# Message passing kernel: two last groups of four gathered tiles, own rows inside the loop, and every twelfth group with two picked tiles

**Trace summary.** One profiled execution on the slowest core, in us unless ns is written; L12 is line 12 of the kernel. 1 busy time (PEld: TensorE's weight loads), 2 busy tenths in 40 slices (PEclk: granted clock), 3 DMA queues, 4 the chain that ended last, 5 costly groups with the idle time before them and its releaser, 6 DMA issues.

```text
span 943.2 us, 30743 instructions
## 1 busy us (share of the span) xinstructions
PE 837.5 (89%) x12742; PEld 717.7 (76%) x12742; DVE 783.6 (83%) x1151; ACT 345.5 (37%) x407; POOL 691.3 (73%) x717
## 2 busy tenths in 40 slices
PE   4689899899999899999899899999899999999975
PEld 3578777788787777788787787788787788788764
DVE  7888888788888888888888888888888888888844
ACT  3533333333333333333333333333333333333333
POOL 3877777777777777777777777777777777777743
PEclk9889999999999999999999999999999999999987
DMA  6422222222222222222222222222222222222202
GB/s 162 115 61 71 66 68 66 67 68 68 70 69 68 66 68 67 68 67 69 67 69 67 68 68 68 65 69 71 66 68 68 66 68 69 67 70 69 62 21 69
DMA packets 66417, 65.97 MB, mean 70 GB/s; under 512 B 29996, under 2 KB 54690, under 8 KB 66244
## 3 DMA queue, kind: packets, MB, share of 16 engines
q0 software_dynamic: 22112, 45.33, 17.4%
q1 hardware_dynamic: 43436, 17.90, 7.4%
q10 hardware_dynamic: 696, 0.26, 0.1%
HBM read 60.17 MB, written 3.27 MB: 67 GB/s over the span
## 4 chain that ended last, share of the span: by engine, by line
POOL 69%; issue 23%; DVE 3%; PE 2%; ACT 1%; DMA 1%; SPq 0%; DVEq 0%; POOLq 0%
POOL ring L273 68%; PE ps L698 1%; DVE norm L387 1%; DMA last_i<-src_last 1%; DVE ps L507 1%; ACT t_middle L351 0%; PE ps L790 0%; DVE u_sb L630 0%; PE ps L689 0%; SPq L201 0%; POOL norm L189 0%; DVE stats L393 0%; DMA ring<-proj,src_sb 0%; DVE ps L502 0%; ACT t_high L349 0%
## 5 line engine op out<-in xcount | busy, mean ns | idle before, releaser
L273 POOL DMA_INDIRECT ring<-proj,src_sb x691 | 662.4, 959 | 210.5 <-issue 210.5
L678 PEld LDWEIGHTS ps<-p_parts,hot_t 128*128 128x128 bf16 x8625 | 493.1, 98 | 23.8 <-issue 0.9
L678 PE MATMUL ps<-p_parts,hot_t 128*128 128x128 bf16 x8625 | 502.2, 219 | 0.0
L689 PE MATMUL ps<-ring,ident 128*128 128x512 f32 x462 | 181.6, 516 | 67.2 <-DMA ring<-proj,src_sb 66.9
L453 DVE TENSOR_TENSOR hot_t<-ps,node_of 128x3200 bf16<-128x3200 int16 x114 | 207.9, 1824 | 3.9
L342 ACT ACTIVATE low_sb<-ps 128x896 f32<-128x896 f32 x116 | 105.8, 912 | 282.5 <-PE ps L689 282.5
L511 DVE TENSOR_TENSOR t_low<-ps,t_middle 128x896 bf16<-128x896 f32 x116 | 125.9, 1085 | 83.6 <-ACT t_middle L351 83.6
L689 PEld LDWEIGHTS ps<-ring,ident 128*128 128x128 f32 x462 | 79.1, 191 | 141.7 <-DMA ring<-proj,src_sb 80.8
L502 DVE TENSOR_TENSOR ps<-ps,low_sb 128x896 f32<-128x896 f32 x116 | 126.5, 1091 | 47.9 <-ACT low_sb L342 30.2
L349 ACT CAST t_high<-ps 128x896 bf16<-128x896 f32 x116 | 104.4, 900 | 146.1 <-DVE ps L502 144.9
L351 ACT CAST t_middle<-ps 128x896 bf16<-128x896 f32 x116 | 104.4, 900 | 134.7 <-DVE ps L507 134.7
(11 more groups left out here) (59 smaller groups left out, 305.9 us busy)
## 6 DMA issues: line engine op xcount, KB each, us to landing
ring<-proj,src_sb POOLq DMA_INDIRECT x691
e_raw<-edge_rows SPq DMA_DIRECT2D x116, 63.0 KB
src_all<-src_narrow SPq DMA_DIRECT2D x115, 32.0 KB
proj<-p_sb SPq DMA_DIRECT2D x5, 320.0 KB, 3.4
out<-norm SPq DMA_DIRECT2D x6, 256.0 KB
x_sb<-x SPq DMA_DIRECT2D x4, 320.0 KB, 4.5
w_raw<-w1b_rows SPq DMA_DIRECT2D x1, 441.0 KB
src_sb<-src_cols SPq DMA_DIRECT2D x1, 413.0 KB, 8.3
```

Of the source, the lines that this page charges most:

```text
L273: nc.gpsimd.indirect_dma_start(ring[:, s, t, :], None, proj, bass.IndirectOffsetOnAxis(ap=src_sb[:, g * TPG + t:g * TPG + t + 1], axis=0)) ...
L678: last = nc.tensor.matmul(z_ps[s][:, DMA_TILES * F:TPG * F], hot_t[:, g % HOTS, c, :], p_parts[:, c, part, :], start=False, stop=False)
L689: last = nc.tensor.matmul(z_ps[s][:, lo:hi], ident[:, :], rows[:, lo:hi], start=False, stop=True)
```

**Timings so far.**

| what | before |
|---|---|
| time, median of 3 (lowest to highest) | 948.11 us (947.67 to 948.62) |
| the profiled execution's own time | 945.05 us |
| its span | 943.2 us |
| TensorE matmul busy | 837.5 us (89%) |
| VectorE busy | 783.6 us (83%) |
| GpSimd busy | 691.3 us (73%) |
| ScalarE busy | 345.5 us (37%) |
| chain that ended last | GpSimd 69%, issue 23%, VectorE 3%, TensorE 2% |
| mean granted TensorE clock | 0.981 |

**Computes.**

```python
h = jnp.maximum(_layernorm(x, axis=-1), 0.0)
m = jnp.concatenate([h[src], edge_w], axis=1)            # 103125 x (128 + 3)
t = jax.nn.leaky_relu(m @ W1.T, negative_slope=0.01)
s = jax.ops.segment_sum(t, dst, num_segments=n_nodes)
deg = jax.ops.segment_sum(jnp.ones((dst.shape[0],)), dst, num_segments=n_nodes)
h_N = s / jnp.maximum(deg, 1.0)[:, None]
out = x + jax.nn.relu(jnp.concatenate([h, h_N], axis=1) @ W2.T + b2)
```

**Patch.**

- The last 8 tiles form two groups of four, all gathered (before: seven tiles, one of them picked, and one tile). Their leaky relu and split are done by VectorE alone into SBUF.
- Groups 14, 26, ..., 98 (eight of them) pick two tiles and gather five. In all 684 tiles are gathered (before 691) and 122 picked (before 115). The source lists have four slots in place of two.
- The own rows are made one tile at a time in groups 2 to 26 of the loop, with the bias added by a second matmul of one row; GpSimd's bias additions go.
- The conversion of the source list stands two chunks later in VectorE's setup.

```diff
+TWICE = tuple(range(14, LATE - 4, 12))
+def picked_tiles(g):
+    if g >= LATE:
+        return 0
+    return 2 if g in TWICE else 1
+def tiles_of(g):
+    return TPG if g < LATE else (LATE_TILES, LAST_TILES)[g - LATE]
+GATHERED = [tiles_of(g) - picked_tiles(g) for g in range(GROUPS)]
...
+RING = 2
+SOURCE_SLOTS = 4
+OWN_FROM = 2
...
-            def gather(g, s, tiles=DMA_TILES):
-                if g >= 2:
-                    pool.wait_ge(z_ready, g - 1)
-                for t in range(tiles):
+            def gather(g, s):
+                if g >= RING:
+                    pool.wait_ge(z_ready, g - RING + 1)
+                for t in range(GATHERED[g]):
...
-            pool.wait_ge(b2_in, 16)
-            for n in range(OUT_STEPS):
-                lo, hi = out_tiles(n)
-                pool.wait_ge(u_done, n + 1)
-                nc.gpsimd.tensor_tensor(u_sb[:, lo:hi, :], u_sb[:, lo:hi, :],
-                                        b2_all[:, :].unsqueeze(1).to_broadcast([P, hi - lo, F]), ALU.add).then_inc(u_biased, 1)
...
+            def keep_own(t):
+                act.wait_ge(u_ps, t + 1)
+                nc.scalar.copy(u_sb[:, t, :], own_ps).then_inc(u_done, 1)
...
             for g in range(1, LATE):
                 low(g, g % 2)
                 upper_parts(g, g % 2)
...
+                if own_tile(g - 1) is not None:
+                    keep_own(own_tile(g - 1))
+            low(LATE, LATE % 2, LATE_TILES)
             low(LAST, LAST % 2, LAST_TILES)
-            upper_parts(LAST, LAST % 2, LAST_TILES)
...
-                if c == 1:
+                if c == 3:
...
+            def end_parts(n, g, s, tiles):
+                whole, rest = (a[:, n, 0:tiles].rearrange("p t f -> p (t f)") for a in (ends_t, ends_rest))
+                least = t_low[:, s, 0:tiles].rearrange("p t f -> p (t f)")
+                dve.wait_ge(low_done, g + 1)
+                if n == 0:
+                    dve.wait_ge(picked, PICKS)
+                nc.vector.tensor_tensor(whole, z_ps[s][:, 0:tiles * F], low_sb[:, s, 0:tiles * F], ALU.max).then_inc(t_ready, 1)
+                dve.wait_ge(t_ready, g + 1)
+                nc.vector.tensor_tensor(rest, whole, upper(whole), ALU.subtract).then_inc(rest_ready, 1)
+                dve.wait_ge(rest_ready, g + 1)
+                nc.vector.tensor_tensor(least, rest, upper(rest), ALU.subtract).then_inc(parts_ready, 1)
...
             def next_sources(g):
-                if g + 3 <= LATE:
-                    one_hot_sources(g + 3)
+                if g + AHEAD < LATE:
+                    for k in range(FIRST_PICK[g + AHEAD], FIRST_PICK[g + AHEAD + 1]):
+                        one_hot_sources(k)
...
+            add_counts(0, LATE)
+            end_parts(0, LATE, LATE % 2, LATE_TILES)
+            add_counts(1, LAST)
             dve.sem_inc(all_counted, 1)
...
+            end_parts(1, LAST, LAST % 2, LAST_TILES)
...
+            def own_part(t):
+
+                if t > 0:
+                    pe.wait_ge(u_done, t)
+                nc.tensor.matmul(own_ps, h_t[:, t * P:(t + 1) * P], w2a_sb[:, :], start=True, stop=False)
+                nc.tensor.matmul(own_ps, ones_row[:, :], b2_row[:, :], start=False, stop=True).then_inc(u_ps, 1)
...
             for g in range(1, LATE):
                 s = g % 2
                 add_gathered(g, s)
                 group(g - 1, 1 - s)
-                edge_part(g + 1, 1 - s)
-                pick(g + 1, 1 - s)
+                if g + 1 < LATE:
+                    edge_part(g + 1, 1 - s)
+                    pick(g + 1, 1 - s)
+                else:
+                    edge_part(LATE, 1 - s, LATE_TILES)
+                if own_tile(g) is not None:
+                    own_part(own_tile(g))
             edge_part(LAST, LAST % 2, LAST_TILES)
...
+            counts(0, LATE, LATE_TILES)
+            add_gathered(LATE, LATE % 2)
+            counts(1, LAST, LAST_TILES)
+            add_gathered(LAST, LAST % 2)
```

More of the change, by code:

```diff
@@ L12 @@
 GROUPS = -(-EDGES // GROUP)
[L13 to L18, removed]
+MOST_GATHERED = TPG - 1
+RING = 2
+END_TILES = -(-EDGES // P) - (GROUPS - 2) * TPG
+LATE_TILES = -(-END_TILES // 2)
+LAST_TILES = END_TILES - LATE_TILES
+assert 0 < LAST_TILES <= LATE_TILES <= 4
 KE = TPG * EDIM
@@ L25, with gathered_by @@
 LATE, LAST = GROUPS - 2, GROUPS - 1
+TWICE = tuple(range(14, LATE - 4, 12))
[6 more added lines that the diff above has]
+GATHERED = [tiles_of(g) - picked_tiles(g) for g in range(GROUPS)]
+FIRST_PICK = [sum(picked_tiles(n) for n in range(g)) for g in range(GROUPS + 1)]
+PICKS = FIRST_PICK[GROUPS]
+PICK_ROWS = -(-PICKS // 2)
+assert PICK_ROWS <= P
+def gathered_by(g):
+    return sum(GATHERED[g % RING:g + 1:RING])
 TILES = -(-NODES // P)
@@ L40 @@
 HOTS = 3
+AHEAD = 3
+SOURCE_SLOTS = 4
+OWN_FROM = 2
 ID_BASE = 8192
@@ L74, in build @@
         w2b_sb = sb("w2b_sb", [F, F])
-        b2_all = sb("b2_all", [P, F])
+        b2_row = sb("b2_row", [1, F])
+        ones_row = sb("ones_row", [1, P])
         w_raw = sb("w_raw", [KS, TPG * F])
@@ L79, in build @@
         signs = sb("signs", [KS, 4])
-        src_sb = sb("src_sb", [P, (LAST_STAGED + 1) * TPG], i32)
+        src_sb = sb("src_sb", [P, GROUPS * TPG], i32)
         dst_i = sb("dst_i", [P, GROUPS * TPG], i32)
@@ L88, in build @@
         columns = sb("columns", [P, NPAD], i16)
-        ring = sb("ring", [P, 2, DMA_TILES, F])
+        ring = sb("ring", [P, RING, MOST_GATHERED, F])
         low_sb = sb("low_sb", [P, 2, TPG * F])
@@ L100, in build @@
         sums = sb("sums", [F, 2, NPAD])
-        last_i = sb("last_i", [GROUPS, PICKED * P], i32)
-        last_n = sb("last_n", [GROUPS, PICKED * P], i16)
-        src_all = sb("src_all", [P, 2, PICKED * P], i16)
+        last_i = sb("last_i", [PICK_ROWS, 2 * P], i32)
+        last_n = sb("last_n", [PICK_ROWS, 2 * P], i16)
+        src_all = sb("src_all", [P, SOURCE_SLOTS, P], i16)
         node_of = sb("node_of", [P, TILES, P], i16)
@@ L112, in build @@
         res = norm
+        ends_t, ends_rest = (hot_t[:, n].rearrange("p c e -> p (c e)").bitcast(fp32)[:, 0:8 * F].rearrange("p (n t f) -> p n t f", n=2, f=F)
+                             for n in range(2))
         def upper(a):
@@ L124, in build @@
         late_x = [flat[:, b * BANK + 3 * P:b * BANK + 3 * P + WIN] for b in (4, 5)]
-        src_pairs = ps[:, 7, 0:PICKED * P // 2]
+        src_pairs = ps[:, 7, 0:P // 2]
         src_ps = src_pairs.bitcast(i16)
@@ L130, in build @@
         degree_cols = ps[:, 7, 4 * WIN:4 * WIN + TILES]
-        own_ps = [ps[:, 3, :], ps[:, 6, :]]
+        own_ps = ps[:, 6, 0:F]
         wide = [flat[:, 2 * b * BANK:2 * b * BANK + TPC * P] for b in range(4)]
@@ L144, in build @@
         proj_ps, proj_sb, proj_out = sem("proj_ps"), sem("proj_sb"), sem("proj_out")
-        u_ps, u_done, u_biased = sem("u_ps"), sem("u_done"), sem("u_biased")
+        u_ps, u_done = sem("u_ps"), sem("u_done")
         span_done, dif_done, trips_done, meta_in, dstf_done = (
@@ L149, in build @@
         parts0, parts1, parts2 = sem("parts0"), sem("parts1"), sem("parts2")
-        gathered = [sem("gathered0"), sem("gathered1")]
+        gathered = [sem(f"gathered{n}") for n in range(RING)]
         edge_in = [sem("edge_in0"), sem("edge_in1")]
-        src_all_in = [sem("src_all_in0"), sem("src_all_in1")]
+        src_all_in = [sem(f"src_all_in{n}") for n in range(SOURCE_SLOTS)]
         edge_done, picked, z_ready, hott_ready = sem("edge_done"), sem("picked"), sem("z_ready"), sem("hott_ready")
@@ L161, in build @@
         fin_ps, fin_mean, fin_sum, fin_relu, out_done = sem("fin_ps"), sem("fin_mean"), sem("fin_sum"), sem("fin_relu"), sem("out_done")
[L163 to L166, removed]
         OUT_TILES = BANK // F
@@ L182, in on_pool, with own_tile @@
             return n in (0, 2)
+        def own_tile(g):
+            return g - OWN_FROM if 0 <= g - OWN_FROM < TILES else None
         POOL_RESTS = 4
@@ L194, in build @@
         out_rows = out[0:FULL * P, :].rearrange("(t p) f -> p t f", p=P)
+        pick_sources = src_narrow.rearrange("r (a e) -> (r a) e", a=2)
         x_rows = x[0:FULL * P, :].rearrange("(t p) f -> p t f", p=P)
@@ L215, in _, with load_sources @@
             sp.wait_ge(narrow_out, 16)
[L217 to L221, removed]
+            def load_sources(g):
+                for k in range(FIRST_PICK[g], FIRST_PICK[g + 1]):
+                    if k >= SOURCE_SLOTS:
+                        sp.wait_ge(hott_ready, k - SOURCE_SLOTS + 1)
+                    sp.dma_start(src_all[:, k % SOURCE_SLOTS, :],
+                                 pick_sources[k:k + 1, :].to_broadcast([P, P])).then_inc(src_all_in[k % SOURCE_SLOTS], 16)
+            for g in range(AHEAD):
+                load_sources(g)
             for c in range(CHUNKS):
@@ L229, in load_edges @@
                 sp.dma_start(e_raw[:, s, :], edge_rows[ds(g, 1)].rearrange("a k e -> (a k) e")).then_inc(edge_in[s], 16)
[L231 to L235, removed]
```

(147 more changed lines are left out.)

6 lines of the change are left out of this document (removed).

**Forecast.** GpSimd's gathers were taken to bound the loop. From 948.1 us, 8.8 came off for seven gathers fewer and 12 for the tail, and 5 were added for stalls: 932 us, range 925 to 940.

**Effect.** New time over old: 1.0136, so slower.

The changed kernel took 961.97 us (median of 4 runs, 958.44 to 963.29) against 948.37 us; the ratio is 1.0136 (95% interval 1.0107 to 1.0166), so it is slower by 13.6 us. The profiled execution took 958.44 us and spans 956.6 us.

What follows compares the result with a forecast made beforehand.

Steps and rivals of the forecast that it cites:

- GpSimd bounds the loop: Loop: 691 gathers at 1.26 us apiece, issue included, set the pace; GpSimd waits for nothing else.
- Seven gathers fewer are 8.8 us less: GpSimd in the loop: 684 gathers remain, saving 7 x 1.26 = 8.8 us.
- The doubles "just fit", and the ring absorbs most of them: Eight double groups: twelve groups' VectorE work, 89.3 us, fits 71 gathers, 89.7; two-group ring absorbs most of TensorE's 4.4 us.
- All stalls, 5 us: All stalls together were put at 5 us, added to the forecast time.
- GpSimd's time for a gather was taken as fixed, 1.26 us: Each gather on GpSimd: 959 ns plus about 0.30 us of issue, 1.26 us, also used for the gathers saved.
- Own rows add about 0.5 us to 25 groups, the slack: TensorE in 25 early groups: about 0.5 us each, the whole 0.58 us slack, so doubles 14 and 26 aren't recovered.
- The tail shrinks by 12 us: Last gather's end to last projection's start: 22.3 us becomes about 10, so 12 us less.
- The way to the other side: VectorE and TensorE wait at each double, 35 us; own rows cost 12; no gather gain; 955 us; slower, chance 0.03.
- a give-back of 28 us: In the 955 us sum, 28 us subtracted for what recovery gives back.

**Why the prediction was wrong.**

The forecast was 932 us (925 to 940) and the kernel took 962 us, against 948 us before.

The main cause is the eight groups that pick two tiles. Without them, and with all else of the change, the kernel took 941.93 us against 946.16 us, 0.45% faster; with them it is 1.36% slower. They cost 17 us net, though they take eight gathers (10 us) off GpSimd: in the profiles GpSimd's pauses grow by 19.6 us, its gathers last 5.1 us longer in all, and the first of them begins 2.7 us later.

- **GpSimd bounds the loop: right for the kernel before.** It had no wait but its own issue time. In the changed kernel it waits 18.3 us for TensorE to free a ring slot, and the pauses beyond its usual 0.3 us add up to 20.7 us, of which 14.4 are such waits; three pauses of 5.2 us in all have no cause in the profile.
- **Seven gathers fewer are 8.8 us less: right as work, lost as time.** The saving needs TensorE and VectorE to follow, and they do not.
- **The doubles "just fit", and the ring absorbs most of them: this is the step that failed.** The sum set VectorE's own time, twelve groups at 7.27 us and 2 us, against GpSimd's 89.7 us, and took TensorE's 4.4 us as a matter of the ring alone. But the engines work in turn: VectorE cannot start a group before TensorE has added it. TensorE's second pick delays that and leaves VectorE idle (2.9 us in one double of the changed kernel). VectorE's second one-hot matrix delays the parts that TensorE waits for. So both costs come one after the other, at different groups. With TensorE's 75 matmuls alone the doubles cost 6.9 us net, with VectorE's matrix alone 4.2 us, with both 17 us; before the 10 us that the fewer gathers save these are about 17, 14 and 27 us, so the two nearly add up. With a ring of three groups, where GpSimd hardly sets the pace, twelve groups with a double took 90.8 us at the full clock: twelve of VectorE's 7.13 us, 2.05 for the second matrix and its copy, and 2.9 of idle time are 90.5. The forecast's sum, 89.3, had no idle time. Twelve groups before took 90.6 us, so with room enough the double groups gain nothing. In the whole run the larger ring gave back 5 of the 13 us; the granted clock was 0.50 for a while at four of the eight doubles, which cost 6.5 us there, so a larger ring at the full clock would have given back more, and whether such a kernel then beats the one before stays open.
- **All stalls, 5 us: mis-sized.** The pauses grew by 19.6 us, and 9.9 us of them are GpSimd's waits after the first two double groups, among the groups with own rows.
- **GpSimd's time for a gather was taken as fixed, 1.26 us: missed.** Slow gathers cost 10.5 us more than before. Some 8 of these are due to one kind of overlap: a gather that begins while VectorE writes a group's destination one-hot matrix from two SBUF operands lasts until 0.82 us after that instruction's end: 58 of 675 after the first groups began so (mean 1.17 us), 24 of 680 before. After a double VectorE catches up, at 7.13 us a group, and its phase slides over GpSimd's. The 5.1 us above are the doubles' part; without doubles the gathers still last 5.3 us more than before.
- **Own rows add about 0.5 us to 25 groups, the slack: mis-sized.** They take 0.83 us (104.64 to 105.47 below). Those groups repeat in 7.7 us, not 7.5, so TensorE recovers nothing there: from a group's last gather to ScalarE's start on it pass 5.2 us at group 12 and 13.4 us at group 26, against 3.1 us in most groups of the kernel before. The own rows cost about 5 us, with the doubles or without them: as ratios to the kernel before, 1.0136 with own rows and doubles against 1.0077 without the own rows, and 0.9955 against 0.9905 where the doubles are left out too. With doubles the cost is 5.2 us more of GpSimd's waits for TensorE; without them GpSimd never waits for TensorE, and 3.8 us are gathers that last longer.
- **The tail shrinks by 12 us: right, and a little less.** From the last gather's end to the end of the kernel 39.8 us became 28.9; to the last projection's start 22.3 became 12.6, where 10 was forecast. With the doubles and the own rows left out, which leaves the new tail, the kernel was 0.95% faster, 9 us.
- **The way to the other side** was named rightly (each double shows its cost, and own rows add to it) and priced at 955 us, with a give-back of 28 us that no row of the kernel before prices, and with a chance of 3 in 100. That chance was far too low: the rows showed TensorE with 0.58 us of slack a group and VectorE with 0.3 us, and both would be loaded.

An own tile in the changed kernel's loop, from the timeline: TensorE's own matmul follows the picks and ScalarE's copy of the tile before at once, and the gathered rows are added right behind it, with no wait for them.

```profile
99.36 0.92 ACT L358 ACTIVATE low_sb<-ps 128x896 f32<-128x896 f32 x1 [2.48 <-PE ps L714]
...
100.38 4.35 PE L703 MATMUL ps<-p_parts,hot_t 128*128 128x128 bf16 x75
...
104.31 0.27 ACT L370 COPY u_sb<-ps 128x128 f32<-128x128 f32 x1
...
104.64 0.49 PE L721 MATMUL ps<-w2a_sb,h_t 128*128 128x128 f32 x2
...
105.05 0.48 PE L722 MATMUL ps<-b_row,ones_row 1*128 1x128 f32 x2
...
105.47 1.56 PE L714 MATMUL ps<-ring,ident 128*128 128x512 f32 x4
...
107.06 0.92 ACT L358 ACTIVATE low_sb<-ps 128x896 f32<-128x896 f32 x1 [2.48 <-PE ps L714]
```

In 22 of the 24 groups whose own matmul has a copy to wait for, it begins 0.05 us after the copy's end, so the way through ScalarE and its copy sets the 7.7 us. TensorE's own work is hardly shorter: its own matmul starts 0.13 us after the last pick, where picks follow each other at 0.06 us, so about 0.07 us a group would be gained without the copy (an estimate; no time was taken of a kernel in which TensorE does not wait for it).

The first gather begins 3.0 us later, and the timelines show where it comes from. SyncE stores the projection only after it has waited for the write of the source list, which begins at 15.3 us in the changed kernel with double groups and without. Its next loads begin at 21.4 us without double groups (first row) and at 24.0 us with them (second row).

```profile
21.37 1.30 SPq L249 DMA_DIRECT2D src_all<-src_narrow  x3
...
24.04 1.30 SPq L249 DMA_DIRECT2D src_all<-src_narrow  x3
```

The first gather then began at 30.9 and 33.7 us. In the four profiled kernels whose list holds 122 tiles these loads begin at 23.1 to 24.0 us, and in the three changed ones whose list holds 114 at 21.0 to 21.4 us. Why the write of the longer list lands later is not shown.

**What to carry to other kernels.**

When work is moved off the bounding engine, add up the path that goes round the other engines, not each engine's busy time: where two engines hand a group back and forth, a lump on one leaves the other idle, and slack of 0.3 to 0.6 us a group did not take lumps of 2 and 4.4 us here. Ask what the loop would take if the bounding engine were free; here it is 90.8 us for twelve groups with a double at the full clock and 92.4 where the clock was lower for a while, against the 90.6 us that the bounding engine already gave. When a change removes one wait, read the granted clock too: with a ring of three groups in place of two, 6.5 us of the time were due to a lower clock. And a change that takes work from the tail should be timed apart from one that adds work to the loop: here it gave 9 us that the loop's part hid.

**What the runs showed of the hardware.**

**A gather on GpSimd is held by a VectorE instruction with two SBUF inputs.** In the changed kernel's timeline the one-hot matrix ends at 366.11 and the gather at 366.93, 0.82 us later; it lasts 1.32 us where others last 0.94.

```profile
365.50 0.61 DVE L496 TENSOR_TENSOR hot<-dst_n,columns 128x448 bf16<-128x448 int16 x1
365.61 1.32 POOL L301 DMA_INDIRECT ring<-proj,src_sb  x1 [0.30 <-issue]
```

Nearly all the gathers that begin under this instruction end 0.80 to 0.83 us after its end, and those that begin under the larger one-hot matrix, whose source list lies in PSUM, last 0.94 us. The Trainium skill, page "SBUF — State Buffer", section "Who interferes with whom", states that a VectorE instruction with two SBUF inputs contends with a GpSimd instruction that reads SBUF, and that the order of issue decides which of two contending instructions blocks. The trace agrees: the gather reads its offsets from SBUF, it began 0.11 us after the VectorE instruction, and its excess of 0.38 us is the 0.50 us that was left of that instruction, less 0.12 us.

**TensorE's clock fell at double groups.** With a ring of three groups in place of two the granted clock was 0.50 at each of the last four doubles, for instance from 611.2 to 614.6 us, after TensorE had waited 2.4 us for VectorE; the two doubles before had the same wait and kept the full clock. 150 matmuls took 9.66 us there, against 8.54 us.

**TensorE's clock was at half in part of the tail.** The rows are those of the windows view: window, its length, busy time of PE, PEld, DVE, ACT and POOL (instructions), granted clock, DMA share, GB/s.

```profile
915.00:922.00 7.00, 6.27 (x99) 5.16 (x96) 3.97 (x8) 2.73 (x3) 5.17 (x7) 1.00 0.19 50
...
930.00:935.50 5.50, 4.43 (x12) 1.60 (x12) 2.97 (x7) 1.19 (x2) 0.00 (x0) 0.50 0.01 3
935.50:940.00 4.50, 4.22 (x49) 4.04 (x49) 2.80 (x6) 0.00 (x0) 0.00 (x0) 0.50 0.00 0
```

TensorE waited 5.2 us for VectorE, from 921.9 to 927.1; from 925.6 on the granted clock is 0.50, the 1.2 GHz level. In the kernel before it was 0.50 in parts of the tail too (914 to 920 and 925 to 930, for instance), so this is no loss of the change alone. Adding four gathered tiles took 2.07 us, against 1.04 us (two of the 513 ns matmuls) at the full level, and the 25 transposes 2.82 us against 1.80 us before. With two such adds, that is up to 3 us of the new tail.
